# Dense cross attention: where the softmax quotient is formed, and how the output projection loads and normalises

### What is the reference?

```python
xn = _layernorm(x, ln_gamma, ln_beta)
q = (xn @ w_q).reshape(B, SQ, 16, 64)                     # 16 heads of 64
k, v = jnp.split(context @ w_kv, 2, axis=-1)              # 1601 keys
scores = jnp.einsum('bqhd,bkhd->bhqk', q * SCALE, k)
attn = jax.nn.softmax(scores, axis=-1)
out = jnp.einsum('bhqk,bkhd->bqhd', attn, v).reshape(B, SQ, 1024)
out = (out @ w_out + b_out) * jnp.tanh(gate[0])
x = _layernorm(x + out, axis=-1)
x = _layernorm(x + _L1_ffn_ref(x, ...), axis=-1)          # fp8 linear layer
```

### What does the change do?

In `attend_wide` the denominators of a head are formed in two halves (queries 0 to 1023 and 1024 to 2047), each spread over 128 partitions, at the ends of key tiles 0 and 1; VectorE takes two reciprocals, each before the maxima of key tiles 1 and 2; GpSimd multiplies the numerators by them after its additions in key tiles 2 and 3; and ScalarE issues four stores of quotients after key tile 4 in place of eight. During the last head the sync engine fetches the output weights and the quotients of the first four heads into buffers that no one uses any more. `finish_wide` loads the other twelve heads by chunks of 512 queries, projects each chunk when it is there, has the gated bias added to `x_tok` by GpSimd, and does the layer norm and the transposes back to `xT` four tiles at a time between the output tiles; the block of that `layer_norm` is gone.

```diff
-        O_out = s.sb("o_out", [P, 3, CH])
+        O_out = s.sb("o_out", [P, 2, CH])
+        inv = s.sb("inv", [P, 2, CH])
...
+            w_out = G.ctxT[:].rearrange("p c n -> p (c n)")[:, 0:XC * D]
+            sp.dma_start(w_out.rearrange("p (c n) -> p c n", c=XC),
+                         A["L1_xattn_w_out"].rearrange("(c p) n -> p c n", p=P)).then_inc(fetched, 16)
+            sp.wait_ge(o_stored, 64 * 2 * KC + 16)
+            for c in range(KC):
+                sp.dma_start(G.xT[:, c], G.wide_sums[c * P:(c + 1) * P, :]).then_inc(fetched, 16)
+            sp.wait_ge(fetched, 16 * (KC + 1))
...
+            def divide(h, p):
+
+                hold(pool, (inverted, 2 * h + 3 + p), (o_taken, 2 * h + 4))
+                nc.gpsimd.tensor_tensor(O_out[:, p], O_out[:, p], inv[:, p], ALU.mult).then_inc(o_ready, 1)
...
+                    if j in (2, 3) and not (isinstance(hb, int) and hb == 0):
+                        divide(hb - 1, j - 2)
...
-            def denominators(h, last=False):
-
-                hold(pe, (added_p, ADDS * (h + 2)), (inverted, h + 1),
-                     (st_out, h + 2 if last else h + 3))
-                for c in range(QC):
-                    mm = nc.tensor.matmul(Den[32 * c:32 * (c + 1), :], G.ones[:, 0:32], total[:, c],
+            def denominators(h, p, last=False):
+
+                hold(pe, (inverted, 2 * h + 2 + p))
+                if p == 0:
+                    hold(pe, (added_p, ADDS * (h + 2)), (st_out, h + 2 if last else h + 3))
+                for r in range(2):
+                    mm = nc.tensor.matmul(Den[r * XH:(r + 1) * XH, :], G.ones[:, 0:XH], total[:, 2 * p + r],
                                           start=True, stop=True, skip_group_check=True)
                 mm.then_inc(o_formed, 1)
...
-                    if j == 0 and not first:
-                        denominators(hb - 1)
+                    if j < 2 and not first:
+                        denominators(hb - 1, j)
...
-                    if j == 2 and not first:
+                    if j == 4 and not first:
...
             def store(h):
-                hold(act, (o_taken, 2 * h + 4), (inverted, h + 2))
+                hold(act, (o_ready, 2 * h + 4))
                 for c in range(QC):
                     half = (c % 2) * XH
-                    act.dma_start(G.wide_sums[bass.ds(h, 1), 0:XH, c * CH:(c + 1) * CH],
+                    act.dma_start(G.wide_sums[bass.ds(h * XH, XH), c * CH:(c + 1) * CH],
                                   O_out[half:half + XH, c // 2]).then_inc(o_stored, 16)
-                    act.dma_start(G.wide_sums[bass.ds(h, 1), XH:XH + 32, c * CH:(c + 1) * CH],
-                                  O_out[32 * c:32 * (c + 1), 2]).then_inc(o_stored, 16)
...
-            def invert(h):
-
-                hold(dve, (o_formed, h + 2), (o_stored, 128 * h + 16))
-                nc.vector.reciprocal(O_out[:, 2], Den[:]).then_inc(inverted, 1)
+            def invert(h, p):
+
+                hold(dve, (o_formed, 2 * h + 3 + p), (o_ready, 2 * h + 1 + p))
+                nc.vector.reciprocal(inv[:, p], Den[:]).then_inc(inverted, 1)
...
-                    for i, c in todo[0:3]:
-                        reduce(ha, i, c)
-                    if j == 1 and not first:
-                        invert(hb - 1)
-                    for i, c in todo[3:]:
+                    if j in (1, 2) and not first:
+                        invert(hb - 1, j - 1)
+                    for i, c in todo:
                         reduce(ha, i, c)
...
 def finish_wide(nc, G, A):
...
-            sp.dma_start(w[:], A["L1_xattn_w_out"].rearrange("(c p) d -> p c d", p=P)).then_inc(w_loaded, 16)
-            sp.dma_start(bias[:], A["L1_xattn_b_out"].rearrange("(o n) -> o n", o=1)).then_inc(w_loaded, 16)
-            sp.dma_start(gate[:], A["L1_xattn_gate"].rearrange("(o n) -> o n", o=1)).then_inc(w_loaded, 16)
-            for c in range(XC):
-                if c >= 2:
-                    sp.wait_ge(normed, c - 1)
-                for j in range(2):
-                    h = 2 * c + j
-                    sp.dma_start(num[j * XH:(j + 1) * XH, c], G.wide_sums[h, 0:XH]).then_inc(loaded[c % 2], 16)
-                    for r in range(2):
-                        sp.dma_start(den[j * XH + 32 * r:j * XH + 32 * (r + 1), c % 2],
-                                     G.wide_sums[h, XH:XH + 32]).then_inc(loaded[c % 2], 16)
+            rows = G.wide_sums.rearrange("(c p) n -> p c n", p=P)
+            for g in range(QC):
+                at = slice(g * CH, (g + 1) * CH)
+                for c in range(0, EARLY, 2):
+                    sp.dma_start(num[:, c:c + 2, at], rows[:, KC + c:KC + c + 2, at]).then_inc(loaded[g], 16)
...
+        @block.gpsimd
+        def _(pool):
+            pool.wait_ge(spread_set, 1)
+            for t in range(QT):
+                nc.gpsimd.tensor_tensor(G.x_tok[:, t], G.x_tok[:, t], spread[:], ALU.add).then_inc(biased, 1)
         @block.tensor
         def _(pe):
-            pe.wait_ge(w_loaded, 48)
-            nc.tensor.matmul(gate_bank[:, 0:1], G.ones[0:1, 0:P], gate[:], start=True, stop=True).then_inc(gated, 1)
-            pe.wait_ge(normed, XC)
-            for t in range(QT):
+            def out(t):
+                if t % 4 == 0:
+                    pe.wait_ge(loaded[t // 4], 16 * EARLY // 2)
                 if t >= 4:
                     pe.wait_ge(added, t - 3)
                 bank = banks[t % 4][:, 0:D]
-                    nc.tensor.matmul(bank, num[:, c, t * P:(t + 1) * P], w[:, c], start=(c == 0), stop=False)
-                nc.tensor.matmul(bank, G.ones[0:1, 0:P], bias[:], start=False, stop=True).then_inc(formed, 1)
+                    rows = G.xT[:, c, at] if c < KC else num[:, c - KC, at]
+                    mm = nc.tensor.matmul(bank, rows, w[:, c], start=(c == 0), stop=(c == XC - 1))
+                mm.then_inc(formed, 1)
+            def turn_back(g):
+                pe.wait_ge(scaled, 4 * (g + 1))
+                if g:
+                    pe.wait_ge(back_taken, KC * g)
+                for c in range(KC):
+                    for k in range(4):
+                        mm = nc.tensor.transpose(back[c][:, k * P:(k + 1) * P],
+                                                 G.x_tok[:, 4 * g + k, c * P:(c + 1) * P], G.ident[:])
+                    mm.then_inc(back_turned, 1)
+            pe.wait_ge(row_loaded, 32)
+            nc.tensor.matmul(row_bank[:, 0:D], G.ones[0:1, 0:P], bias[:], start=True, stop=True)
+            nc.tensor.matmul(row_bank[:, D:D + 1], G.ones[0:1, 0:P], gate[:], start=True, stop=True).then_inc(spread_formed, 1)
+            for t in range(QT):
+                out(t)
+                if t >= 6 and t % 4 == 2:
+                    turn_back(t // 4 - 1)
+            turn_back(G4 - 1)
...
+            def root(g):
+                act.wait_ge(agg, 4 * (g + 1) + 1)
+                nc.scalar.activation(dev[:, 4 * g:4 * g + 4], mv[:, 4 * g:4 * g + 4, 1], ACT.Sqrt,
+                                     bias=eps[:]).then_inc(rooted, 1)
+            def take_back(g):
+                for c in range(KC):
+                    act.wait_ge(back_turned, KC * g + c + 1)
+                    nc.scalar.activation(G.xT[:, c, 4 * g * P:4 * (g + 1) * P], back[c][:], ACT.Copy).then_inc(back_taken, 1)
+            act.wait_ge(spread_formed, 1)
+            nc.scalar.activation(tgate[:], row_bank[:, D:D + 1], ACT.Tanh).then_inc(gate_ready, 1)
+            act.wait_ge(gate_ready, 1)
+            nc.scalar.activation(spread[:], row_bank[:, 0:D], ACT.Copy, scale=tgate[:]).then_inc(spread_set, 1)
+            for g in range(G4):
+                root(g)
+                take_back(g)
...
-            for c in range(XC):
-                dve.wait_ge(loaded[c % 2], 6 * 16 * (c // 2 + 1))
-                nc.vector.tensor_tensor(num[:, c], num[:, c], den[:, c % 2], ALU.mult).then_inc(normed, 1)
+            def scale(g):
+                dve.wait_ge(rooted, g + 1)
+                nc.vector.reciprocal(dev[:, 4 * g:4 * g + 4], dev[:, 4 * g:4 * g + 4]).then_inc(dev_set, 1)
+                dve.wait_ge(dev_set, g + 1)
+                for t in range(4 * g, 4 * g + 4):
+                    nc.vector.tensor_scalar(G.x_tok[:, t], G.x_tok[:, t], mv[:, t, 0:1], dev[:, t:t + 1],
+                                            ALU.subtract, ALU.mult).then_inc(scaled, 1)
+            nc.vector.memset(eps[:], EPS).then_inc(agg, 1)
             dve.wait_ge(gate_ready, 1)
             for t in range(QT):
+                dve.wait_ge(biased, t + 1)
                 dve.wait_ge(formed, t + 1)
                 nc.vector.scalar_tensor_tensor(out=G.x_tok[:, t], in0=banks[t % 4][:, 0:D], scalar=tgate[:],
                                                in1=G.x_tok[:, t], op0=ALU.mult, op1=ALU.add).then_inc(added, 1)
+                if t % 4 == 0 and t:
+                    scale(t // 4 - 1)
+                dve.wait_ge(added, t + 1)
```

(79 more changed lines are left out.)

### What does the profiler show before the change?

The page is one execution under the profiler, slowest core; times in us unless marked ns, Lnnn a source line. Parts: engine busy times, 40 slices in busy tenths (PEclk is TensorE's granted clock), DMA queues, the critical chain, the costliest instruction groups (busy, mean ns, idle before and its releaser), DMA issues. The chain is left out here.

```text
span 8693.6 us, 157925 instructions
## 1 busy us (share of the span) xinstructions
PE 6502.8 (75%) x31114; PEld 2666.4 (31%) x31240; DVE 6476.1 (74%) x41675; ACT 4444.7 (51%) x8491; POOL 3965.1 (46%) x2643
## 2 busy tenths in 40 slices
PE   6998477774677767998566777776657899999974
PEld 3333222221222224665222232222223322222213
DVE  4664899999999994554799999999996444444424
ACT  1665466664666652112567777776655332323320
POOL 0001355553555541221456666665644065656650
PEclk7999666665666667999677777776767999999986
DMA  2000000000000000000000000000000411111122
GB/s 75 19 22 12 31 8 5 8 5 4 8 5 8 8 2 17 22 15 16 32 9 5 7 8 9 6 9 5 6 5 19 164 31 31 38 40 31 31 47 64
DMA packets 81575, 193.10 MB, mean 22 GB/s; under 512 B 23728, under 2 KB 38062, under 8 KB 77230
## 3 DMA queue, kind: packets, MB, share of 16 engines
q1 hardware_dynamic: 72366, 169.98, 7.0%
q10 hardware_dynamic: 8192, 12.59, 0.6%
HBM read 118.97 MB, written 62.76 MB: 21 GB/s over the span
## 5 line engine op out<-in xcount | busy, mean ns | idle before, releaser
L2152 DVE TENSOR_REDUCE l1xc_part_max<-l1xc_by_query 128x1 f32<-128x512 f32 (+1 forms) x1024 | 559.5, 571 | 753.3 <-PE l1xc_by_query L2011 731.4
L2110 ACT ACTIVATE l1xc_prob<-l1xc_less_max 128x512 f32<-128x512 f32 (+1 forms) x832 | 451.2, 594 | 1004.4 <-PE l1xc_less_max L2025 935.9
L582 PE MATMUL l1ac_by_query<-l1ac_k_stack,l1ac_q_stack 97*128 (+1 forms) x1024 | 423.0, 470 | 695.8 <-ACT keep_xT L677 364.2
L770 DVE MAX8 l1ac_cand<-l1ac_score 128x8 f32<-128x39 f32 (+1 forms) x6656 | 863.1, 192 | 31.8 <-ACT l1ac_score L677 17.0
L552 POOL TENSOR_SCALAR l1ac_lost<-l1ac_score,l1ac_tops 128x2048 bf16<-128x2048 f32 x128 | 696.0, 5437 | 411.4 <-DVE l1ac_tops L789 387.1
L582 PE MATMUL l0xc_by_query<-l0xc_k_stack,l0xc_q_stack 97*128 (+2 forms) x1024 | 375.1, 431 | 664.8 <-ACT keep_xT L677 448.7
L770 DVE MAX8 l1ac_cand<-keep_xT 128x8 f32<-128x39 f32 (+1 forms) x6656 | 863.0, 191 | 4.4
L1973 POOL TENSOR_TENSOR l1xc_total<-l1xc_total,l1xc_prob 128x2048 f32<-128x2048 f32 (+1 forms) x176 | 794.2, 4513 | 72.3 <-POOL l1xc_v_tile L1983 72.0
L770 DVE MAX8 l0xc_cand<-l0xc_score 128x8 f32<-128x31 f32 (+1 forms) x6656 | 800.9, 182 | 27.6 <-ACT l0xc_score L677 15.8
L552 POOL TENSOR_SCALAR l1ac_lost<-keep_xT,l1ac_tops 128x2048 bf16<-128x2048 f32 x128 | 696.3, 5440 | 244.4 <-DVE l1ac_tops L789 244.4
L770 DVE MAX8 l0xc_cand<-keep_xT 128x8 f32<-128x31 f32 (+1 forms) x6656 | 801.7, 182 | 4.4
(11 more groups left out here) (479 smaller groups left out, 14320.9 us busy)
## 6 DMA issues: line engine op xcount, KB each, us to landing
l1xc_k<-wide_k SPq DMA_DIRECT2D x32, 400.2 KB
moe_w<-in_L_ffn_mlp_w_dram SPq DMA_DIRECT2D x16, 512.0 KB, 4.2
wide_q<-l1xp_full SPq DMA_DIRECT2D x8, 1024.0 KB, 3.9
wide_q_parts<-l1xp_parts SPq DMA_DIRECT2D x16, 512.0 KB, 5.5
l1xc_q_hm<-wide_q_parts SPq DMA_DIRECT2D x32, 256.0 KB, 3.8
l1xc_q<-wide_q SPq DMA_DIRECT2D x32, 256.0 KB
wide_sums<-l1xc_o_out ACTq DMA_DIRECT2D x64, 128.0 KB, 2.3
l1xf_num<-wide_sums SPq DMA_DIRECT2D x16, 512.0 KB, 11.6
```

The source lines that it names most:

```text
L582: nc.tensor.matmul(sA[c % 2][:, 0:w], Qm[0:SHIFT_ROW, bass.ds(at + i * P, P)], Kb[0:SHIFT_ROW, bass.ds(at + a, w)], start=True, stop=True) ...
L770: seg = nc.vector.max(new[:, j:8 * NSEG:NSEG], score[i % 4][:, a:a + w])
L2110: nc.scalar.activation(prob[0:n, buf(j), c], yP[c % 2][0:n], ACT.Exp).then_inc(y_taken, 1)
L2152: nc.vector.tensor_reduce(part_max[:, i % 2, c:c + 1], a_bank(i, c)[:, 0:w], AX.X, ALU.max).then_inc(a_taken, 1)
```

### How long did it take before?

| | |
|---|---|
| time, median of 3 (lowest to highest) | 8678.82 us (8678.73 to 8685.87) |
| the profiled execution's own time, its span | 8695.39 us, 8693.6 us |
| busy share PE, DVE, ACT, POOL | 75%, 74%, 51%, 46% |
| one head of the attention, 7893 to 7985 us: busy PE, DVE, ACT, POOL; clock | 86.65, 40.01, 29.29, 56.80 us of 92; 1.00 |
| between the attention and the first product, 8440 to 8464 us: PE, DMA, clock | 0.58 us, 184 GB/s, 0.50 |
| the eight products, 8464 to 8538 us: PE, DVE, DMA, clock | 3.95 us, 18.32 us, 192 GB/s, 0.50 |

### What was predicted before the run?

It took TensorE to pace the attention and everything from there to the fp8 layer as serial. Loop 0, within 10 us; finish, including the last head's 7 us loss, 80 us less: 8600 us, range 8584 to 8615.

### What happened to the run time?

Change in run time: -1.2%.

The kernel after takes 8583.24 us (median of 4, 8577.81 to 8592.09), the kernel before 8682.35 us beside it: 99 us less, a ratio of 0.9884 with a 95% interval of 0.9867 to 0.9901. The profiled execution took 8577.81 us, its span is 8576.0 us. The forecast 8600 us had the direction; the time lies just under its range.

A forecast was written before the change was run, and what follows sets the result against it.

The forecast's parts named there:

- The attention loop: Over 15 heads, second denominators (about 1 us a head) against the 1.11 us wait behind store issues: net 0, within 10 us.
- The stretch from the last head to the fp8 layer: Everything between attention and fp8 layer is serial; the layer norm ends at 8540 instead of near 8620, 80 us less.
- The last head and the end of the attention: In the last head GpSimd's quotients add 3 us; at its end second denominators, reciprocal and quotient, less four issues, add 4.
- The first chunk: In the finish, 1.5 MB at about 190 GB/s arrives some 8 us after issue, so output tiles start near 8465.
- An output tile: In the finish, sixteen instructions a tile for eighteen, of 4.27 us, make 3.8 us; 16 tiles take 61 us.
- Three rounds of transposes: Between the output tiles in the finish, the layer norm's transposes add 6 us.
- The tail of the norm: After the last output tile, the end of the layer norm adds 6 us, from 8534 to 8540.
- The way to a slower time: In each head reciprocals, second denominators and quotients land on TensorE's chain, 3.4 + 1 + 2.3 us; 100 us back, 8699 us; slower: 0.02.

The follow-up runs named there:

- the run with 64 partitions: Kernel after's attention without early fetches, with the kernel before's finish on stored quotients, loaded a head at a time into 64 partitions; 8639.88 us against 8688.22, ratio 0.9947.

### Why was the prediction right or wrong?

**The main cause.** The kernel became 99 us faster (8682.35 to 8583.24 us) mostly because the finish no longer waits for 17 MB. Before, 86.3 us lay between the first load and the first output product; now 7.1 do. The experiments divide the gain as follows. Counted from the last head's maxima to the first product: storing quotients, so that the reciprocals' half of the bytes and the products on VectorE fall away, gave 43.8 us (189.5 to 145.7); loading into 128 partitions at a time instead of 64 gave 16.7 (129.0); fetching weights and four heads during the last head, and cutting the rest into chunks of 512 queries, gave 18.6 together (110.4), of which each alone, when undone, cost 8.5 and 10.2. Behind the first product, taking the bias off TensorE gave 11.1 us (90.8 to 79.7) and joining the norm 8.7 (to 71.0). These add up to 98.9 us; the traces of before and after, set side by side, give 98.7. The steps of 8 to 11 us rest on one trace each, and a stage repeats to some 1.4 us. In the step of 11.1 us the early fetches and the chunks changed too; the shorter tiles alone, 3.45 us for 4.27, make 13.1. The attention loop gained another 0.45 us a head at full clock.

**The stretch from the last head to the fp8 layer.** The forecast took it as serial and expected 80 us less. That was right in kind and wrong in size: 98.7 us. Four terms were mis-sized.

- *The last head and the end of the attention were to lose 7 us. This is the step that failed in mechanism; it lost 0.1.* The forecast took GpSimd, busy 70 of 95 us, for the engine that leads the last head, and added 3 us to it for the quotients. Its last addition does release the denominators, but up to there GpSimd waits for TensorE's products once in each key tile, so that it has slack. In the timeline of the kernel before:

```profile
8425.27 0.23 POOL L1983 COPY l1xc_v_tile<-l1x_v 65x64 f32<-65x64 f32 x1 [0.26 <-PE l1xc_o_sum L2037]
...
8435.18 1.93 PE L2047 MATMUL l1xc_den<-l1xc_total,keep_ones 128*32 128x512 f32 x8 [2.67 <-POOL l1xc_total L1973]
```

  With the quotients it stops waiting for TensorE through eight additions and then waits as before, well ahead of the end, so it has caught up. In the timeline of the kernel after:

```profile
8380.66 0.25 POOL L1997 COPY l1xc_v_tile<-l1x_v 128x64 f32<-128x64 f32 x1
...
8391.05 0.24 POOL L1997 COPY l1xc_v_tile<-l1x_v 128x64 f32<-128x64 f32 x1 [0.26 <-PE l1xc_o_sum L2055]
```

  What the forecast missed was in the same head of the kernel before: eight store issues in a row held ScalarE, TensorE waited 3.40 us, and behind that wait its granted clock was 0.57 (timeline, then a window of the kernel before):

```profile
8376.16 1.09 ACT L2110 ACTIVATE l1xc_prob<-l1xc_less_max 128x512 f32<-128x512 f32 x2 [4.77 <-issue]
8377.30 0.60 PE L2021 MATMUL l1xc_less_max<-l1xc_shift,l1xc_onesb 2*128 2x512 bf16 x2 [3.40 <-ACT l1xc_prob L2110]
```

```profile
8376.00:8384.00 8.00, 6.70 (x16) 1.51 (x16) 0.00 (x0) 2.17 (x4) 2.20 (x3) 0.57 0.10 25
```

  With only these stores split, the stretch from the maxima to the fp8 layer was 6.3 us shorter. After, that wait is gone too, and the denominators start 5.1 us earlier against the maxima, where the forecast had them 3 us later; the second half of denominators and reciprocal then takes 5.2 us back, where 4 were forecast.
- *The first chunk was to be there 8 us after its issue, at 190 GB/s, and the tiles to start near 8465.* The chunk took 7.1 us, and that it came so close is partly luck. The rate was read from loads into 64 and 32 partitions; loads into 128 partitions ran at 394 GB/s in the kernel after, at which 1.5 MB take 4 us. The other 3 us, an estimate by difference, pass before the bytes flow and after they have landed, and the forecast had no term for them. Besides, 8465 was written for a sum that makes 8463 (8447.75, plus 7, plus 8). In all the way came out 3 us shorter.
- *An output tile was to take 3.8 us, sixteen eighteenths of 4.27.* It takes 3.45. The two bias instructions had cost 0.41 us each and not the average of 0.24: sixteen tiles make 5.6 us.
- *Three rounds of transposes were to cost 6 us.* They cost 0.87 each, 2.6 in all. The timeline of the kernel after has a round of transposes and the first products of two tiles, 3.46 us apart:

```profile
8463.50 1.04 PE L2279 MATMUL l1xf_back<-keep_ident,keep_x_tok 128*128 128x128 f32 x8
8464.37 1.03 PE L2270 MATMUL l1xf_bank<-keep_ctxT,keep_xT 128*128 128x256 f32 x4
...
8467.83 1.03 PE L2270 MATMUL l1xf_bank<-keep_ctxT,keep_xT 128*128 128x256 f32 x4
```

The tail of the norm was forecast at 6 us and took 5.8.

**The attention loop** was to come out even, give or take 10 us. Right: it gained 8 us between the two traces, 6 to 7 of them at full clock. The waits behind the stores cost 1.2 us a head (forecast 1.11), and what came in for them, the second denominators among it, 0.7 (forecast 1). Four issues fit, as expected.

**The way to a slower time** had the second reciprocals and GpSimd's quotients land on TensorE's chain, 6.7 us a head. They did not. From 6950 to 8300 us TensorE waited 2.2 us in all for VectorE's maxima, against 2.1 before, though VectorE now spends 3.36 us twice a head ahead of them, and a head takes 91.9 us for 92.35.

**The range.** 8584 us was its lower end and 8583.24 was measured. The four terms erred on the same side, by 7, 3, 5.6 and 3.4 us; that is 19 us, more than the 16 that the range allowed downwards. The 0.8 us by which the time lies under the range is less than the scatter of the runs (8577.81 to 8592.09 us); the 19 us of the terms is not. Terms read off one trace and rounded up one by one do not scatter around their sum.

### What carries over to other kernels?

In a stage where the DMA engines are busy to 1.0 and no other engine sets the pace, count bytes first, then how many partitions one load writes: storing the quotient instead of numerator and reciprocal was worth 44 us here, and 128 partitions for 64 another 17. An engine's queue that issues transfers and computes as well stops computing for about 0.6 us an issue; spread the issues over the tiles that have slack. An average over unlike instructions misprices the one that is taken away: take its own spacing from the timeline.

### What did the runs show of the hardware that was not expected?

**The rate of a load depends on the partitions it writes.** With the DMA engines fully busy in both, loads of 64 rows of 8 KB moved 221 GB/s and loads of 128 such rows 406 GB/s. The Trainium skill states this, in "SBUF — State Buffer", section "Door 1: The DMA port swizzle (why `[64,N]` ≈ `[32,N]`)": partitions 0 to 63 reach half of the ports, so that a load into them tends to some 218 GB/s, and one into all 128 to some 436. Both traces agree with it. The same page adds, under "Can I just issue two DMAs to hit both halves?", that two transfers to the two halves do not run side by side; in the run with 64 partitions the loads went to either half in turn, and 221 GB/s agrees.

**A matmul instruction with one row of weights costs more than one with 128.** The timeline of the kernel before, a tile's last two instructions and the next tile's first, with idle time before the weights:

```profile
8543.63 0.29 PEld L2246 LDWEIGHTS l1xf_bank<-l1xf_bias,keep_ones 1*128 1x128 f32 x2 [0.33 <-issue]
8543.63 0.69 PE L2246 MATMUL l1xf_bank<-l1xf_bias,keep_ones 1*128 1x256 f32 x2
...
8544.25 3.32 PEld L2245 LDWEIGHTS l1xf_bank<-l1xf_w,l1xf_num 128*128 128x128 f32 x16 [0.33 <-issue]
```

Without the two the tile went from 4.27 to 3.45 us, so each had cost 0.41 us, where the sixteen of 128 rows take 0.22 each. On both sides of them the weights are loaded only after 0.33 us of nothing.

**At the turn of the loop the clock falls in some heads and not in others.** The loop over heads has two heads in its body and turns six times. At each turn TensorE stands still for up to 2 us. The kernel after, 6950 to 8300 us (us in total, times, longest):

```profile
PE l1xc_less_max L2039 <- issue: 11.3, 6, 2.0
```

The eight heads without a turn take 91.9 us, one of them 92.1, at a granted clock of 1.00 in each. The six with a turn take 93.5 to 101.6 us. Two of these six, at the same place, first one in which the clock stays, then one in which it falls:

```profile
7769.00:7777.00 8.00, 5.93 (x26) 1.52 (x26) 1.29 (x2) 2.40 (x5) 7.54 (x3) 1.00 0.60 140
7777.00:7785.00 8.00, 8.00 (x37) 2.09 (x36) 5.24 (x6) 3.26 (x6) 0.42 (x2) 1.00 0.52 112
...
7576.00:7584.00 8.00, 5.99 (x21) 1.61 (x24) 1.18 (x2) 2.17 (x5) 7.49 (x3) 0.86 0.64 144
7584.00:7592.00 8.00, 8.00 (x21) 1.41 (x18) 1.97 (x5) 1.09 (x2) 0.00 (x0) 0.50 0.50 118
```

TensorE is busy 5.93 and 5.99 of 8 us, and then throughout. In the first head the granted clock stays at 1.00 and the head takes 93.5 us; in the second it falls to 0.50, that is 1.2 of 2.4 GHz, stays there for some 17 us, and the head takes 101.4. The profiled executions of before and after had two such heads each, those of the other experiments two or three. In the one with split stores alone the clock fell to 0.50 at three of the six turns and was back within 4 us, and no head took more than 94.1 us; its six heads with a turn are together 24.5 us shorter than before, 7 by the issues and 17 by the clock. That execution was one of the two fastest of six, which spread over 18 us. What decides whether the clock falls, and for how long, was not tried and stays open.
